# Turned items of two newer by two older field blocks, spread from block 7 on, their z added in PSUM

### What does this kernel compute?

```python
e = jnp.stack([tbl_0[ids[:, 0]], ..., tbl_31[ids[:, 31]]], axis=1)
p = e[:, ROW_IDX]                                 # the 496 pairs
q = e[:, COL_IDX]
z = jnp.einsum('bne,hne,bnh->bn', p, kernel, q)   # kernel: (64, 496, 64)
h = jnp.concatenate([z, dense_ctx], axis=1)
h = jnp.maximum(h @ W_top1 + b_top1, 0.0)         # 512 by 512
h = jnp.maximum(h @ W_top2 + b_top2, 0.0)         # 512 by 256
y = h @ W_top3
```

### What was edited?

The diff below is cut to its core; `TURNS` lists pairs of newer blocks (`k`, `k + 1`) and pairs of older ones (`j`, `j + 1`), and each of the 8 turns has four items, one for each quarter of the batch. Groups go from 112 to 96, turned items from 16 to 32, and the sum stays 128. A turned contraction has 16 matmuls of 256 columns where it had 8 of 512. The first turned items come in block 7, and those on GpSimd only behind group 66.

```diff
-S0 = 10
-NJ = 4
-TURNED = [(j, t) for j in range(NJ) for t in range(BT)]
-
-
-
-GROUPS = [(k, j) for k in range(NK) for j in range(k + k % 2) if k not in range(S0, S0 + 4) or j >= NJ]
+
+OLDER = {6: 2, 8: 4, 10: 4, 12: 4, 14: 2}
+TURNS = [(k, j) for k in OLDER for j in range(0, OLDER[k], 2)]
+TURNED = [(n, t) for n in range(len(TURNS)) for t in range(BT)]
+
+
+
+GROUPS = [(k, j) for k in range(NK) for j in range(k + k % 2) if j >= OLDER.get(k - k % 2, 0)]
 NG = len(GROUPS)
 FIRST_GROUP = [next((g for g, x in enumerate(GROUPS) if x[0] == k), 0) for k in range(NK)]
 NT = 2 * NG
 
 
-ITEMS = []
+
+ITEMS, ON_POOL = [], []
+POOL_FROM = 66
+due, n = 0, 0
 for g, (k, j) in enumerate(GROUPS):
     ITEMS += [("group", g)]
-    n = (g - FIRST_GROUP[S0 + 3]) // 2
-    if g % 2 == 1 and 0 <= n < len(TURNED):
+    due += 0.6 if g >= POOL_FROM else 0.36
+    ready = n < len(TURNED) and g >= FIRST_GROUP[TURNS[TURNED[n][0]][0] + 1]
+    if not ready:
+        due = min(due, 1)
+    elif due >= 1 and g + 1 not in FIRST_GROUP and g + 2 not in FIRST_GROUP and g < NG - 4:
         ITEMS += [("turned", TURNED[n])]
+        if g >= POOL_FROM and n % 2 == 1:
+            ON_POOL += [TURNED[n]]
+        due, n = due - 1, n + 1
+assert n == len(TURNED), n
...
-ON_POOL = [TURNED[n] for n in (4, 6, 8, 10, 11, 13, 15)]
...
-NP = NG + 4 * NJ
+NP = NG + 4 * len(TURNS)
...
-    FILLS += [("turned z", 0)] if i == NI - 1 else []
...
-def turned_z_row(j, side, f):
-
-    return 2 + side, 32 * (f // 2) + 32 - 2 * NJ + 2 * j + f % 2
+def turned_z_row(n, side, i, f):
+
+    return 2 + side, 32 * f + 32 - 2 * len(TURNS) + 2 * n + i
...
+        z_turned = sb("z_turned", [P, BT, 2, P])
...
-        z_turned = rest2[:].rearrange("p i w -> p (i w)").rearrange("p (t s m) -> p t s m", t=BT, s=2)
...
-            return t_ps[:, FILL[("item", NI - 2) if m < 2 else ("turned z", 0)] % T_SLOTS, m % 2, :]
+            return t_ps[:, FILL["item", NI - 3 + m // 2] % T_SLOTS, m % 2, :]
...
+            nc.gpsimd.memset(z_turned[:], 0.0).then_inc(z_turned_zeroed, 1)
...
-                if k == S0:
-                    pool.wait_ge(f_transposed, LOOKED_UP[-1] + 1)
-                    nc.gpsimd.memset(z_turned, 0.0).then_inc(z_turned_zeroed, 1)
...
-                pairs = tile.rearrange("p (s a b) e -> p s a b e", s=2, a=4)
-                at = 32 - 2 * NJ + 2 * j
-                nc.gpsimd.tensor_tensor(z_turned[:, t, :, :].rearrange("p s (a m) -> p s a m", a=4)[:, :, :, at:at + 2],
-                                        pairs[:, :, :, :, 0], pairs[:, :, :, :, 1], ALU.add).then_inc(turned_on_pool, 1)
+                _, row = turned_z_row(turn, 0, 0, 0)
+                for s in range(2):
+                    pairs = tile[:, 8 * s:8 * s + 8, :].rearrange("p (i f) e -> p f i e", i=2)
+                    last = nc.gpsimd.tensor_tensor(
+                        z_turned[:, t, s, :].rearrange("p (f m) -> p f m", f=4)[:, :, row:row + 2],
+                        pairs[:, :, :, 0], pairs[:, :, :, 1], ALU.add)
+                last.then_inc(turned_on_pool, 1)
...
-                    for f in range(8):
-                        _, row = turned_z_row(j, s, f)
-                        last = nc.scalar.activation(tile[:, 8 * s + f, :], tile[:, 8 * s + f, :], ACT.Copy,
-                                                    accum_out=z_turned[:, t, s, row:row + 1])
+                    for i in range(2):
+                        for f in range(4):
+                            _, row = turned_z_row(turn, s, i, f)
+                            of = tile[:, 8 * s + 4 * i + f, :]
+                            last = nc.scalar.activation(of, of, ACT.Copy, accum_out=z_turned[:, t, s, row:row + 1])
...
-                    dve.wait_ge(z_turned_added, 1)
...
-            def add_turned_z():
-                dve.wait_ge(z_transposed, 1)
-                nc.vector.tensor_tensor(z_sb[:, 2:4, :], t_ps[:, FILL["turned z", 0] % T_SLOTS, :, :], z_sb[:, 2:4, :],
-                                        ALU.add).then_inc(z_turned_added, 1)
...
-                n = GATHERED.index(S0)
-                if x == TURNED[0]:
-                    for block in range(4):
-                        dve.wait_ge(gathered[n + block], 128)
-                fields = emb[:, n:n + 4, t:t + 1, :].rearrange("p c o w -> p o c w").broadcast_to([P, 2, 4, 2 * EMBED])
-                nc.vector.tensor_tensor(prod[:, i % P_SLOTS, :, :].rearrange("p s (c w) -> p s c w", c=4),
-                                        t_ps[:, FILL["item", i] % T_SLOTS, :, :].rearrange("p s (c w) -> p s c w", c=4),
+                n = GATHERED.index(k)
+                if t == 0:
+                    dve.wait_ge(gathered[n], 128)
+                    dve.wait_ge(gathered[n + 1], 128)
+                fields = emb[:, n:n + 2, t:t + 1, :].rearrange("p c o w -> p o c w").broadcast_to([P, 4, 2, 2 * EMBED])
+                nc.vector.tensor_tensor(prod[:, i % P_SLOTS, :, :].rearrange("p s (i c w) -> p (s i) c w", i=2, c=2),
+                                        t_ps[:, FILL["item", i] % T_SLOTS, :, :].rearrange(
+                                            "p s (i c w) -> p (s i) c w", i=2, c=2),
                                         fields, ALU.mult).then_inc(p_made, 1)
...
-            def transpose_turned_z():
+            def add_turned_z():
                 pe.wait_ge(turned_on_pool, len(ON_POOL))
                 pe.wait_ge(turned_on_act, len(ON_ACT))
-                slot_free(pe, FILL["turned z", 0])
                 for s in range(2):
                     for t in range(BT):
-                        last = nc.tensor.transpose(t_ps[:, FILL["turned z", 0] % T_SLOTS, s, P * t:P * (t + 1)],
-                                                   z_turned[:, t, s, :], ident[:])
-                last.then_inc(z_transposed, 1)
+                        nc.tensor.matmul(z_ps[:, s, P * t:P * (t + 1)], z_turned[:, t, s, :], ident[:],
+                                         start=False, stop=False)
...
             def contract_turned(x):
-                j, t = x
+                turn, t = x
+                j = TURNS[turn][1]
                 i = ITEM["turned", x]
                 slot_free(pe, FILL["item", i])
-                at = K_AT["turned", j]
+                at = K_AT["turned", turn]
                 if t == 0:
                     wait_for_k(at, 4)
-                for side in range(2):
-                    half = slice(64 * side, 64 * side + 64)
-                    for a in range(0, P, 32):
-                        last = nc.tensor.matmul(t_ps[a:a + 32, FILL["item", i] % T_SLOTS, side, :],
-                                                feat[half, j, P * t + a:P * t + a + 32],
-                                                k_sb[half, at:at + 4, :].rearrange("p c w -> p (c w)"),
-                                                start=True, stop=True, tile_position=(64 * side, a))
+                for b in range(2):
+                    columns = slice(4 * EMBED * b, 4 * EMBED * (b + 1))
+                    for side in range(2):
+                        half = slice(64 * side, 64 * side + 64)
+                        for a in range(0, P, 32):
+                            last = nc.tensor.matmul(t_ps[a:a + 32, FILL["item", i] % T_SLOTS, side, columns],
+                                                    feat[half, j + b, P * t + a:P * t + a + 32],
+                                                    k_sb[half, at + 2 * b:at + 2 * b + 2, :].rearrange("p c w -> p (c w)"),
+                                                    start=True, stop=True, tile_position=(64 * side, a))
...
-            pe.wait_ge(p_made, NI - 1)
+            pe.wait_ge(p_made, NI - 2)
             for n in (0, 1):
                 sum_h1((0, 1), n)
+            add_turned_z()
             for m in range(m, NG // BATCH_G):
                 sum_batch(m)
-            pe.wait_ge(z_turned_added, 1)
```

More of the change, by code:

```diff
@@ L207, in dlrm_tower @@
         turned_on_act = sem("turned_on_act")
-        z_transposed = sem("z_transposed")
-        z_turned_added = sem("z_turned_added")
         dense_loaded = sem("dense_loaded")
@@ L241, in slot_free @@
                 what, n = FILLS[fill - T_SLOTS]
-                if what == "turned z":
-                    eng.wait_ge(z_turned_added, 1)
-                elif what == "item":
+                if what == "item":
                     eng.wait_ge(p_made, n + 1)
@@ L388, in make_z @@
                     dve.wait_ge(dense_loaded, 16 * NZ)
-                else:
-                    dve.wait_ge(z_turned_added, 1)
                 nc.vector.tensor_tensor(z_sb[:, 2 * n:2 * n + 2, :], z_ps[:], z_sb[:, 2 * n:2 * n + 2, :],
                                         ALU.add).then_inc(z_made, 1)
-            def add_turned_z():
-                dve.wait_ge(z_transposed, 1)
-                nc.vector.tensor_tensor(z_sb[:, 2:4, :], t_ps[:, FILL["turned z", 0] % T_SLOTS, :, :], z_sb[:, 2:4, :],
```

(34 more changed lines are left out.)

### Where does the old version spend its time?

One profiled execution on the slowest core, in us unless ns is written; L12 is line 12 of the kernel. 1 busy time (PEld: TensorE's weight loads), 2 busy tenths in 40 slices (PEclk: granted clock), 3 DMA queues, 4 the chain that ended last, 5 costly groups with the idle time before them and its releaser, 6 DMA issues.

```text
span 222.0 us, 7326 instructions
## 1 busy us (share of the span) xinstructions
PE 214.0 (96%) x3225; PEld 80.0 (36%) x3225; DVE 172.1 (78%) x170; ACT 51.1 (23%) x312; POOL 126.2 (57%) x152
## 2 busy tenths in 40 slices
PE   7899999999897999999999999999999999999994
PEld 3344433333332333333333333323333333433441
DVE  3998477898686888888889989969999999942111
ACT  3312011110101010011010129967545346000101
POOL 4887777777777877777777775051455554100000
PEclk9699999999999999999999999999999999999999
DMA  5603231514134262626262324303021100000000
GB/s 199 227 18 63 85 119 33 122 34 118 32 96 149 33 209 33 212 33 213 34 209 38 115 28 128 94 3 99 3 94 38 62 3 3 0 3 0 0 0 0
DMA packets 7988, 16.56 MB, mean 75 GB/s; under 512 B 2571, under 2 KB 2703, under 8 KB 7958
## 3 DMA queue, kind: packets, MB, share of 16 engines
q1 hardware_dynamic: 4630, 12.69, 17.4%
q0 software_dynamic: 3328, 3.41, 7.9%
HBM read 16.10 MB, written 0.00 MB: 73 GB/s over the span
## 4 chain that ended last, share of the span: by engine, by line
PE 58%; POOL 22%; ACT 7%; issue 7%; DMA 3%; DVE 1%; DVEq 0%; ACTq 0%
PE t_ps L549 28%; POOL emb L299 22%; PE z_ps L569 14%; ACT prod L334 7%; PE t_ps L603 6%; PE t_ps L531 4%; PE t_ps L623 3%; DMA emb<-tbl,ids_sb 2%; PE t_ps L501 2%; DMA ids_sb<-ids 1%; DVE prod L431 1%; DVE prod L420 1%; PE t_ps L511 0%; DVE prod L452 0%; ACT feat L325 0%
## 5 line engine op out<-in xcount | busy, mean ns | idle before, releaser
L431 DVE TENSOR_TENSOR prod<-t_ps,feat 128x1024 f32<-128x1024 f32 x112 | 132.2, 1218 | 23.6 <-PE t_ps L549 21.6
L299 POOL DMA_INDIRECT emb<-tbl,ids_sb x104 | 101.9, 980 | 32.4 <-issue 31.2
L549 PE MATMUL t_ps<-feat,k_sb 64*32 64x512 f32 x1792 | 110.6, 591 | 0.3 <-DVE prod L431 0.3
L569 PE MATMUL z_ps<-prod,ones_at 64*32 64x512 f32 x896 | 59.5, 589 | 0.0
L549 PEld LDWEIGHTS t_ps<-feat,k_sb 64*32 64x32 f32 x1792 | 32.1, 106 | 57.8 <-issue 45.2
L334 ACT ACTIVATE prod<-prod 128x64 f32<-128x64 f32 x144 | 34.5, 241 | 21.4 <-DVE prod L420 21.4
L312 POOL TENSOR_TENSOR prod<-prod 128x512 f32<-128x512 f32 (+4 forms) x35 | 21.4, 611 | 29.4 <-DVE prod L420 27.3
L325 ACT ACTIVATE feat<-t_ps 128x512 f32<-128x512 f32 x13 | 7.8, 596 | 97.2 <-PE t_ps L501 86.8
L569 PEld LDWEIGHTS z_ps<-prod,ones_at 64*32 64x32 f32 x896 | 17.2, 107 | 30.9 <-issue 26.8
L334 ACT ACTIVATION_READ_ACCUMULATOR prod<-prod 128x1 f32 x144 | 26.9, 187 | 0.0
L420 DVE TENSOR_TENSOR prod<-t_ps,emb 128x1024 f32<-128x1024 f32 x16 | 19.5, 1218 | 0.6 <-PE t_ps L531 0.6
(11 more groups left out here) (46 smaller groups left out, 62.2 us busy)
## 6 DMA issues: line engine op xcount, KB each, us to landing
k_sb<-k_tiles SPq DMA_DIRECT2D x16, 512.0 KB, 4.1
emb<-tbl,ids_sb POOLq DMA_INDIRECT x104, 2.9
z_sb<-short_tables SPq DMA_DIRECT2D x2, 512.0 KB, 4.8
z_sb<-dense_z SPq DMA_DIRECT2D x4, 256.0 KB
w_sb<-w SPq DMA_DIRECT2D x4, 256.0 KB
w_sb<-short_tables SPq DMA_DIRECT2D x1, 512.0 KB, 3.5
w_sb<-w SPq DMA_DIRECT2D x1, 512.0 KB
ids_sb<-ids SPq DMA_DIRECT2D x1, 64.0 KB, 1.9
```

The lines of the kernel that those rows point to most:

```text
L299: pool.indirect_dma_start(emb[:, n, t, EMBED * i:EMBED * (i + 1)], None, tables[f], bass.IndirectOffsetOnAxis(ap=ids_sb[:, t, f:f + 1], ax ...
L431: nc.vector.tensor_tensor(prod[:, i % P_SLOTS, :, :], t_ps[:, FILL["item", i] % T_SLOTS, :, :], row_fields, ALU.mult).then_inc(p_made, 1)
L549: last = nc.tensor.matmul(t_ps[a:a + 32, FILL["item", i] % T_SLOTS, side, :], k_sb[at, K_AT["group", g], a:a + 32], feat[at, x, :], start= ...
L569: last = nc.tensor.matmul(z_ps[a:a + 32, i, :], ones_at[half, 31 - at:63 - at], prod[half, ITEM["group", g] % P_SLOTS, side, :], start=(at ...
```

### What were the times without the change?

| what | before |
|---|---|
| median of 3 runs | 223.22 us |
| the profiled execution's own time | 223.85 us |
| its span | 222.0 us |
| TensorE busy | 214.0 us (96%) |
| VectorE busy | 172.1 us (78%) |
| ScalarE busy | 51.1 us (23%) |
| GpSimd busy | 126.2 us (57%) |
| granted TensorE clock, mean | 0.992 |

### What did the forecast say?

Gathers were taken to set the pace up to block 8, TensorE from there. Terms: 6.9 saved - 3.8 gathers + 2.7 returned - 2.6 ScalarE delays and smaller matmuls = 3.2 us, so 220.0 us, between 217.0 and 223.8; faster 0.77.

### Did it help?

Slower: a run takes 3.1% more time than it did.

| what | before | after |
|---|---|---|
| median of the runs | 223.16 us (4) | 230.06 us (4) |
| ratio, 95% interval | | 1.0306, 1.0264 to 1.0347 |
| the profiled execution's own time | 223.85 us | 230.63 us |
| its span | 222.0 us | 228.8 us |
| TensorE busy | 214.0 us | 213.2 us |

The account below looks back on a forecast made before the run.

Parts of the forecast that it names:

- allowed 1 us for late copies: ScalarE, summing most of 32 turned items at 3.9 us each, about one every 4.4 us, delays some copies: 1 us lost.
- the wait of 0.6 us between transposes and copy: Between a block's transposes and its copies: the 0.6 us stay as they are.
- the sums of 16 groups, 6.9 us, leave TensorE: 16 more groups become turned items, so 16 shares of sums at 0.43 us leave TensorE: 6.9 us.
- gathers early on take back 3.8 us of it: TensorE waits some 2.5 us more for block 8's gather and about 1.3 us more at block 9.
- thinning out ScalarE's sums before block 14 gives back 2.7 us: Turned sums delaying block 14's copy thin out; chain from block 8 takes 125.0 us, needs 122.3: 2.7 us come back.
- The items' need of 122.3 us: TensorE from block 8 on: 80 groups at 1.29, 16 turned items at 0.86, 8 transposes at some 0.7 us.
- contractions of 256 columns cost 1 to 2 us more, and in the worst case 9: Turned contractions' doubled loads and matmuls cost 1 to 2 us over 32 items; at 1.15 us each, 9 us.
- The 225 us that I gave for the worst case: If 256 columns hide weight loads badly, the gain is gone and, with ScalarE's delays, the kernel ends at 225 us.
- the z matmuls replace transposes of the same size: In the tail, z matmuls take the place of equally large transposes: no change in time.

### Why was the prediction wrong?

The main cause: with twice as many turned items, three quarters of them on ScalarE, the copies of the blocks' transposed fields stand in ScalarE's queue behind turned sums of 3.9 us each. The forecast allowed 1 us for this; it cost 7.0 us. With the copies put ahead of the sums of the last three items, and nothing else changed, the kernel took 223.06 us instead of 230.06.

How a late copy becomes 7 us can be read from block 10. Its transposes began at 90.1 us, but one turned sum was still running and another waited ahead of it; the copy ran at 94.4 us, VectorE stood 3.93 us, and TensorE, with three slots in `t_ps`, ran two items ahead and stopped as well. Four blocks show it, and TensorE waited 5.2 us in total. In the profiled execution its clock then adds to the bill. The stretches 90:95, 95:98.4 and 98.4:104 us of the changed kernel (busy us of TensorE, its weight loads, VectorE, ScalarE and GpSimd, then granted clock, DMA share, GB/s):

```profile
90.00:95.00 5.00, 2.64 (x60) 1.24 (x52) 1.19 (x2) 4.99 (x39) 3.77 (x5) 0.97 0.72 237
95.00:98.40 3.40, 3.36 (x40) 1.02 (x48) 3.28 (x3) 0.89 (x8) 2.48 (x4) 0.55 0.12 27
98.40:104.00 5.60, 5.60 (x136) 1.93 (x113) 4.59 (x5) 3.91 (x33) 4.38 (x5) 1.00 0.15 29
```

After the pause of 2.4 us the granted clock was 0.55, so nearly all of the 3.4 us behind it ran at 1.2 GHz of 2.4: a contraction and a batch of sums took 1.96 + 1.45 = 3.4 us, where 1.09 + 0.86 is usual. With the copies first the same stretch has a clock of 1.00. So 5.2 us of waits and 1.5 us of slow clock make up most of the 7.4 us between the profiled executions of these two kernels (230.63 and 223.21 us). The clock's part isn't in every execution: one of the changed kernel's four has a mean granted clock of 1.00 and still took 229.53 us, so the waits are the main loss. Nor does the length of a pause settle what the clock does. Behind one of 2.44 us, for block 7's gather, it stayed at 1.00:

```profile
58.13 0.66 PE L501 MATMUL t_ps<-ident,emb 128*128 128x128 f32 x4 [2.44 <-DMA emb<-tbl,ids_sb]
```

```profile
58.13:61.50 3.37, 3.37 (x76) 1.92 (x84) 1.22 (x1) 0.60 (x1) 2.66 (x3) 1.00 0.17 33
```

The Trainium skill, "TensorE: Matmul & The Clock Gate", What's actually happening, has 1.2 GHz as the default state, which activity releases. The trace agrees in part: 0.55 behind the one pause, 1.00 behind the other.

The step of the forecast that failed is the one that took ScalarE's load as a rate and allowed 1 us for late copies, where they cost 7.0. One turned sum of 3.9 us every 4.4 us fits on average. But the schedule puts three turned items within nine before block 10, at positions 36, 38 and 41 with the block at 44, and a queue in order makes the copy wait for those not yet summed. The forecast had also left the wait of 0.6 us between transposes and copy as it was. The Trainium skill, "Perfetto Trace Analysis", Tensor Engine Instruction, calls the execution queues of ScalarE, VectorE and GpSimd strictly first in, first out; the trace agrees: at 94.42 us the copy starts as the last sum ends, 4.3 us after the transposes began.

The other steps, one by one:

- That the sums of 16 groups, 6.9 us, leave TensorE: right. The records of the sums went from 896 to 768, and a batch of 16 still takes 0.86 us.
- That gathers early on take back 3.8 us of it: right in kind, and near in size. With two blocks' gathers left out in both kernels (and half of ScalarE's sums, too), the changed kernel gained 6.3 us and the one before 2.1: about 4.2 us, though the times without the gathers have an interval of 1.6 us either way. TensorE's waits for gathers say nearly the same: 5.2 us in the changed kernel with half of ScalarE's sums, 1.3 us in the one before. Turned items come from the blocks that the gathers were already late for, so TensorE was spared work where it had to wait anyway.
- That thinning out ScalarE's sums before block 14 gives back 2.7 us: wrong in size. With half of ScalarE's sums left out the kernel before fell only to 222.12 us, so about 1.05 us could come back (0.3 to 1.6 by the interval), and four late copies took the place of that one. Of the 2.7 us that I had found by subtraction, 1.02 were the transposes of the turned z, on the chain just before the last item. The items' need of 122.3 us was also too low: its own terms give 122.6, and 123.0 with the 0.75 us that a block's transposes cost in the chain.
- That contractions of 256 columns cost 1 to 2 us more, and in the worst case 9: neither. A turned contraction takes 0.86 us with 32 records as with 16. The Trainium skill, "TensorE: Matmul & The Clock Gate", Wait — 56ns, not 53.3ns?, gives a floor of about 25 ns from start to start; 0.86 us over 32 records is 27 ns, just above it. The 225 us that I gave for the worst case do not follow from its terms either: 9 us in place of 1.6 lead from 220.0 to 227.4.
- That the z matmuls replace transposes of the same size: off by 0.8 us. Eight transposes took 1.02 us, eight float32 matmuls with the identity are 16 records and take 1.78 us.

The sum by these sizes: -6.9 + 4.2 - 1.05 + 7.0 + 0.8 = 4.1 us, measured 6.9. No run isolates the other 2.8 us, but the traces place most of them, by an estimate. From block 9's transposes to the last item (78.06 to 193.00 us) the changed kernel with the copies first has 125 contractions and batches of sums of 0.86 us and seven blocks' transposes of 0.75 us. That is 112.8 us, and it took 114.9. In the kernel before with half of ScalarE's sums the same stretch (80.68 to 193.56 us) has 124 of 0.86 us, seven of 0.75 and the 1.02 us for the turned z: 112.9 us, and it took 112.9. So some 2 us are short stops that the changed order of items has past block 9 and the other has not. The longest, 0.84 us at 142 us, is a wait for VectorE, which had an addition to `z_sb` of 1.21 us between its products; in the changed kernel itself VectorE stood on the chain for most of 139 to 173 us. What causes the others stays open. The start varies too: in the eight profiles block 1's transposes begin at 16.6 to 16.8 us in four and at 17.8 to 18.1 us in the other four, with kernels of both item orders among each.

### What carries over to other kernels?

A queue in order has two prices: its load, and what stands behind what in it. Before work is moved to an engine that is 23% busy, look for the short instruction in its queue that others wait for, and put that one first; here a few lines of order were worth 7.0 us, and halving the work itself 7.2. And count what a saving is worth stage by stage: part of TensorE's sums was taken away early, where the gathers set the pace, and some 4 of 6.9 us went into waiting.

### What did the runs show of the hardware?

- Matmuls of 64x32 tiles need no more time at 256 columns than at 512 for the same columns in all: 0.86 us for 32 records as for 16, weight loads included (L532 after, L531 before).
- Behind a pause of TensorE of 2.40 us the granted clock was 0.55 for 3.4 us, some 1.5 us on top of the wait. Behind one of 2.44 us in the same execution it stayed at 1.00, so the length of the pause alone doesn't tell; what else decides is open.
- In float32 eight transposes of 128x128 take 1.02 us and eight matmuls of the same size 1.78 us.
